# A second Sturm sweep with 32 points a partition instead of 128, and a parabola through four values in place of a secant through two

### What is the reference?

```python
def _L0_gnn_ref(features, A, W1, b1, W2, b2):
    deg = jnp.sum(A, axis=0) + jnp.sum(A, axis=1) - jnp.diagonal(A)
    d_inv_sqrt = jnp.where(deg > 0, jax.lax.rsqrt(deg), 0.0)
    L = jnp.diag(deg) - A
    L_norm = d_inv_sqrt[:, None] * L * d_inv_sqrt[None, :]
    _, U = jnp.linalg.eigh(L_norm)
    agg = jnp.einsum('mn,bnd->bmd', U.T, features)
    h = jax.nn.relu(agg @ W1 + b1)
    out = h @ W2 + b2
    return jnp.einsum('nm,bmd->bnd', U, out)
...
h = jnp.maximum(_layernorm(x), 0.0)          # x: (32, 256, 128), adj: (256, 256)
x = x + _L0_gnn_ref(h, adj, W1, b1, W2, b2)
h = jnp.maximum(_layernorm(x), 0.0)
x = x + _L1_gnn_ref(h, adj, ...)             # two graph products, then LSTMs over windows of 1 to 4
```

### Which lines change?

The second sweep evaluates 32 points a partition, eight for each eigenvalue. Six of these span the coarse cell in five fine cells, and one lies beyond each end of it. TensorE and ScalarE handle eight of the narrow rows at a time, so a piece has 256 columns in place of 512. At the end of the sweep the polynomial's values at four points around the crossing are collected, scaled by the largest of them, and the root of a parabola through them gives the position in the cell. For that ScalarE takes one square root, in its program ahead of the loop that starts the spectral layer.

```diff
@@ -43,9 +43,9 @@
     LANES = N // ROWS
     BLK = STEPS // 2
     NCH = BLK // CH
-    WIDTH = (64, 128)
-    PTS = max(WIDTH)
-    FINE = PTS // LANES
+    WIDTH = (64, 32)
+    PTS = 128
+    FINE = WIDTH[1] // LANES
     SPAN = 4.0
     SWEEPS = len(WIDTH)
     WY_LAST = 2 * NCH * SWEEPS - 1
@@ -143,7 +143,7 @@
         uvs = tmp[:].rearrange("p r (i w) -> p (r i) w", w=PTS)
-        size = sb("size", [P, 2, LANES]); frac = sb("frac", [P, LANES])
+        near = sb("near", [P, 4, LANES]); diff = sb("diff", [P, 3, LANES]); disc = sb("disc", [P, 2, LANES]); root_in = sb("root_in", [P, 2, LANES]); root_at = sb("root_at", [P, 2, LANES]); peak = sb("peak", [P, LANES]); bend = sb("bend", [P, LANES]); slope = sb("slope", [P, LANES]); dips = sb("dips", [P, LANES]); parity = sb("parity", [P, 1]); frac = sb("frac", [P, LANES])
         rc_flat = RC[:].rearrange("p n j -> p (n j)")
 
         dl4, q4, r4, gam, delta, aa, bb, zl, zr = (o_rows[:, i:j] for i, j in (
...
@@ -203,7 +203,7 @@
             return 32 + (j + 1) % 4
 
         PER = 2 * NCH
-        pieces = [sum(16 * WIDTH[m // PER] // 512 for m in range(n) if m % PER != PER - 1) for n in range(SWEEPS * PER + 1)]
+        pieces = [sum(16 // min(8, 512 // WIDTH[m // PER]) for m in range(n) if m % PER != PER - 1) for n in range(SWEEPS * PER + 1)]
 
         def halves(t):
             return t.rearrange("p (b n) -> p b n", b=NB)
@@ -283,7 +283,7 @@
             for t, val in ((NG, 0.0), (RC, -1.0), (V, 0.0), (sgn, 1.0)):
                 g.memset(t[:], val).then_inc(S["consts"], 1)
             g.memset(eps_col[:], EPS).then_inc(S["consts"], 1)
-            g.iota(fine[:], pattern=[[1, FINE]], base=0, channel_multiplier=0, allow_small_or_imprecise_dtypes=True).then_inc(S["consts"], 1)
+            g.iota(fine[:], pattern=[[1, FINE]], base=-1, channel_multiplier=0, allow_small_or_imprecise_dtypes=True).then_inc(S["consts"], 1)
 
             g.iota(junk2[:].rearrange("p b (q a r) -> p (b q) a r", a=2, r=ROWS), pattern=[[2 * ROWS, LANES], [0, 2], [2, ROWS]], base=1 - N, channel_multiplier=0, allow_small_or_imprecise_dtypes=True).then_inc(S["consts"], 1)
 
@@ -569,14 +569,16 @@
                     if n + 1 < 2 * (s + 1) * NCH:
                         if n >= 2:
                             act.wait_ge(S["sweep_ps"], n - 1)
-                        g, i = 512 // w, pieces[n]
+                        g, i = min(8, 512 // w), pieces[n]
                         for q in range(2):
                             for c in range(o, o + 8, g):
                                 act.wait_ge(S["sum_ps"], i + 1)
-                                a(chg[:, q, c:c + g, 0:w], bank[6 + i % 2][:].rearrange("p (i w) -> p i w", w=w), ACT.Abs).then_inc(S["abs_ready"], 1)
+                                a(chg[:, q, c:c + g, 0:w], bank[6 + i % 2][:, 0:g * w].rearrange("p (i w) -> p i w", w=w), ACT.Abs).then_inc(S["abs_ready"], 1)
                                 i += 1
                 act.wait_ge(S["ends_ps"], 2 * s + 1)
                 a(down[:, :, 0:w], bank[6][:, 0:2 * w].rearrange("p (i w) -> p i w", w=w), ACT.Copy).then_inc(S["down_cp"], 1)
+            act.wait_ge(S["disc_ready"], 1)
+            a(disc[:, 1], disc[:, 0], ACT.Sqrt).then_inc(S["disc_root"], 1)
             for c in range(PAIRS + 1):
                 if c < PAIRS:
                     act.wait_ge(S["hT_ps"], c + 1)
@@ -777,20 +779,20 @@
                     pe.wait_ge(S["sign_consts"], 2)
                 elif n % 2 == 0:
                     pe.wait_ge(S["sgn_carry"], n // 2)
-                g, i = 512 // w, pieces[n]
+                g, i = min(8, 512 // w), pieces[n]
                 for q in range(2):
                     for o in range(8 * (n % 2), 8 * (n % 2) + 8, g):
                         if i >= 2:
                             pe.wait_ge(S["abs_ready"], i - 1)
-                        mm(bank[6 + i % 2][:], identb[:], sgn[:, q, o:o + g, 0:w], start=True, stop=False)
-                        mm(bank[6 + i % 2][:], identb[:], sgn[:, q, o + 1:o + g + 1, 0:w], start=False, stop=True).then_inc(S["sum_ps"], 1)
+                        mm(bank[6 + i % 2][:, 0:g * w], identb[:], sgn[:, q, o:o + g, 0:w], start=True, stop=False)
+                        mm(bank[6 + i % 2][:, 0:g * w], identb[:], sgn[:, q, o + 1:o + g + 1, 0:w], start=False, stop=True).then_inc(S["sum_ps"], 1)
                         i += 1
 
             def total(n, w, first=False, done=True):
-                g = 512 // w
+                g = min(8, 512 // w)
                 for q in range(2):
                     for o in range(8 * (n % 2), 8 * (n % 2) + 8, g):
-                        last = mm(bank[0][:], folds, chg[:, q, o:o + g, 0:w], start=(first and q == 0 and o == 8 * (n % 2)), stop=False)
+                        last = mm(bank[0][:, 0:g * w], folds, chg[:, q, o:o + g, 0:w], start=(first and q == 0 and o == 8 * (n % 2)), stop=False)
                 if first:
                     last = mm(bank[0][:, 0:w], folds, offs[:].to_broadcast([P, w]), start=False, stop=False)
                 if done:
@@ -1042,6 +1044,8 @@
                 link(stt(out=A[:, b], in0=ident[:, b], scalar=rs[:, b:b + 1], in1=adj_sb[:, b], op0=ALU.mult, op1=ALU.subtract))
                 ins = stt(out=A[:, b], in0=A[:, b], scalar=dinv[:, b:b + 1], in1=drow[:], op0=ALU.mult, op1=ALU.mult)
             ins.then_inc(S["lap_rdy"], 1)
+            link(v.tensor_reduce(parity[:], ident[:, 0, 1:P:2], AX.X, ALU.add))
+            link(ts(parity[:], parity[:], 2.0, -1.0, ALU.mult, ALU.add))
             dve.wait_ge(S["lt_rdy"], 1)
             link(tt(A[:], A[:], halves(bank[2][:]), ALU.add))
             ts(A[:], A[:], 0.5, None, ALU.mult).then_inc(S["half_upd"], 1)
@@ -1184,7 +1188,7 @@
                     link(ts(lam[:, 0:w], grid[:], step, bnd[:, 3:4], ALU.mult, ALU.add))
                 else:
                     f = w // LANES
-                    step = step / (f - 1)
+                    step = step / (f - 3)
                     by_lane = lam[:, 0:w].rearrange("p (q i) -> p q i", q=LANES)
                     link(stt(out=by_lane, in0=fine[:, 0:f].unsqueeze(1).to_broadcast([P, LANES, f]), scalar=step,
                              in1=lo[:].unsqueeze(2).to_broadcast([P, LANES, f]), op0=ALU.mult, op1=ALU.add))
@@ -1280,7 +1284,7 @@
                 tt(m0, m4, m2, ALU.mult)
                 total = shift_sum[:, 0:w]
                 dve.wait_ge(S["sweep_ps"], 2 * (s + 1) * NCH)
-                v.tensor_reduce(total, bank[0][:].rearrange("p (g i) -> p i g", i=w), AX.X, ALU.add).then_inc(S["sweep_used"], 1)
+                v.tensor_reduce(total, bank[0][:, 0:w * min(8, 512 // w)].rearrange("p (g i) -> p i g", i=w), AX.X, ALU.add).then_inc(S["sweep_used"], 1)
                 dve.wait_ge(S["sweep_used"], s + 1)
                 link(stt(out=total, in0=m3, scalar=0.0, in1=total, op0=ALU.is_gt, op1=ALU.subtract, reverse1=True))
                 link(stt(out=total, in0=m0, scalar=0.0, in1=total, op0=ALU.is_gt, op1=ALU.add))
@@ -1292,31 +1296,57 @@
                     tt(ind0, ind0, ind1, ALU.subtract).then_inc(S["loc_in"], 1)
                     dve.wait_ge(S["loc_ps"], 1)
                     found = bank[7][:].rearrange("p (q i) -> p q i", q=LANES)
-                    link(tt(junk3, found[:, :, 0:w], tau_col[:].unsqueeze(2).to_broadcast([P, LANES, w]), ALU.is_lt))
-                    link(v.tensor_reduce(cnt[:], junk3, AX.X, ALU.add))
+                    link(tt(junk3[:, :, 0:w], found[:, :, 0:w], tau_col[:].unsqueeze(2).to_broadcast([P, LANES, w]), ALU.is_lt))
+                    link(v.tensor_reduce(cnt[:], junk3[:, :, 0:w], AX.X, ALU.add))
                     link(tt(cnt[:], cnt[:], found[:, :, w], ALU.mult))
                     link(stt(out=cnt[:], in0=found[:, :, w + 1], scalar=float(w), in1=cnt[:], op0=ALU.mult, op1=ALU.add))
                 else:
-                    by_q = by_lanes(m4)
-                    ends_p = rc_flat[:, 0:2 * w].rearrange("p (e q i) -> p e q i", e=2, q=LANES)
-                    under = by_lanes(rc_flat[:, 2 * w:3 * w])
-                    crossing = by_lanes(rc_flat[:, 3 * w:4 * w])[:, :, 0:f - 1]
+                    by_q, c = by_lanes(m4), f - 3
+                    around = rc_flat[:, 0:4 * LANES * c].rearrange("p (e q i) -> p e q i", e=4, q=LANES)
+                    under = by_lanes(rc_flat[:, 2 * PTS:2 * PTS + w])
+                    crossing = rc_flat[:, 3 * PTS:3 * PTS + LANES * c].rearrange("p (q i) -> p q i", q=LANES)
                     link(tt(under, by_lanes(total), tau_col[:].unsqueeze(2).to_broadcast([P, LANES, f]), ALU.is_lt))
-                    mark(tt(crossing, under[:, :, 0:f - 1], under[:, :, 1:f], ALU.subtract))
+                    mark(tt(crossing, under[:, :, 1:c + 1], under[:, :, 2:c + 2], ALU.subtract))
                     n_cross = n_link[0]
                     mark(v.tensor_reduce(cnt[:], under, AX.X, ALU.add))
                     n_cnt = n_link[0]
                     dve.wait_ge(S["dve_link"], n_cross)
```

(46 more changed lines are left out.)

### What does the profiler show before the change?

The page is one execution under the profiler, slowest core; times in us unless marked ns, Lnnn a source line. Parts: engine busy times, 40 slices in busy tenths (PEclk is TensorE's granted clock), DMA queues, the critical chain, the costliest instruction groups (busy, mean ns, idle before and its releaser), DMA issues.

```text
span 1459.8 us, 24303 instructions
## 1 busy us (share of the span) xinstructions
PE 1220.2 (84%) x5807; PEld 994.5 (68%) x5811; DVE 1162.2 (80%) x5726; ACT 724.5 (50%) x2655; POOL 304.1 (21%) x1498
## 2 busy tenths in 40 slices
PE   6888999999996667777729756649999999999998
PEld 4677777777775555555526522627797789999997
DVE  7999999999889999888899999976832455555655
ACT  2444444455554445533324344502244878877676
POOL 5233333333333333333310000020000011010100
PEclk9999999999999999999999887869999999999999
DMA  7000000000000000000000000000000000001001
GB/s 188 1 1 1 2 1 1 1 1 1 1 1 1 1 1 1 1 1 1 1 0 1 1 1 0 1 0 1 1 1 1 1 1 1 1 1 30 14 18 59
DMA packets 23396, 12.58 MB, mean 9 GB/s; under 512 B 5075, under 2 KB 22230, under 8 KB 23254
## 3 DMA queue, kind: packets, MB, share of 16 engines
q1 hardware_dynamic: 23254, 11.03, 2.8%
HBM read 6.83 MB, written 4.19 MB: 8 GB/s over the span
## 4 chain that ended last, share of the span: by engine, by line
PE 48%; DVE 38%; issue 8%; ACT 6%; DMA 0%; DVEq 0%
PE bank L898 9%; PE bank L900 5%; PE bank L907 5%; DVE A L1130 5%; PE pair L720 5%; PE bank L724 4%; PE bank L727 4%; ACT tm L496 3%; DVE A L1120 3%; PE pair L898 3%; DVE RC L1216 3%; DVE zc L1124 2%; DVE O L1224 2%; PE bank L709 2%; DVE NG L1089 2%
## 5 line engine op out<-in xcount | busy, mean ns | idle before, releaser
L654 ACT ACTIVATE H<-bank,gate_b 128x128 f32<-128x128 f32 (+2 forms) x468 | 167.4, 467 | 50.7 <-PE bank L900 37.7
L724 PE MATMUL bank<-O,y 128*128 128x2 f32 x510 | 149.2, 362 | 45.1 <-DVE y L1070 43.2
L709 PE MATMUL bank<-ident,O 128*128 128x128 f32 x382 | 148.3, 457 | 42.9 <-DVE O L1110 37.4
L724 PEld LDWEIGHTS bank<-O,y 128*128 128x128 f32 x510 | 128.0, 312 | 60.7 <-DVE y L1070 55.3
L709 PEld LDWEIGHTS bank<-ident,O 128*128 128x128 f32 x382 | 60.2, 198 | 130.8 <-DVE O L1110 130.8
L898 PE MATMUL bank<-O,WlT 128*128 128x128 f32 (+1 forms) x672 | 144.8, 326 | 4.6 <-DVE O L1517 2.8
L732 PE MATMUL pair<-ident,pc 128*128 128x128 f32 x381 | 145.1, 450 | 2.8 <-DVE pc L1091 0.7
L498 ACT ACTIVATE ncp<-pc,RC 128x2 f32<-128x2 f32 (+1 forms) x254 | 72.9, 287 | 100.9 <-DVE RC L1093 100.9
L327 POOL TENSOR_TENSOR ym<-y,below 128x2 f32<-128x2 f32 (+1 forms) x254 | 49.6, 195 | 350.8 <-DVE y L1078 243.3
L1120 DVE SCALAR_TENSOR_TENSOR A<-pair,cx,A 128x254 f32<-128x254 f32 (+63 forms) x380 | 121.7, 320 | 0.3
L898 PEld LDWEIGHTS bank<-O,WlT 128*128 128x128 f32 x672 | 110.6, 190 | 16.6 <-ACT H L654 8.4
(11 more groups left out here) (466 smaller groups left out, 3213.6 us busy)
## 6 DMA issues: line engine op xcount, KB each, us to landing
X<-in_x SPq DMA_DIRECT2D x2, 2048.0 KB, 11.3
out<-X SPq DMA_DIRECT2D x32, 128.0 KB, 1.9
adj_sb<-in_adj SPq DMA_DIRECT2D x1, 256.0 KB, 2.9
W1s<-in_L_gnn_W SPq DMA_DIRECT2D x1, 64.0 KB, 9.1
W2s<-in_L_gnn_W SPq DMA_DIRECT2D x1, 64.0 KB, 3.3
Wg0s<-in_L_gnn_Wg SPq DMA_DIRECT2D x1, 64.0 KB, 3.0
Wg1s<-in_L_gnn_Wg SPq DMA_DIRECT2D x1, 64.0 KB, 2.8
Wl<-in_L_gnn_Wih SPq DMA_DIRECT2D x1, 0.5 KB, 6.7
```

The lines of the kernel that those rows point to most:

```text
L654: ins = a(gates[:, q, i, 0:n], gate_at(p, q, i), fn, bias=gate_b[:, p - 1, i:i + 1])
L709: ins = nc.tensor.transpose(xb[:, b * P:(b + 1) * P], R[:, b, k, 0:1].to_broadcast([P, P]), idf)
L724: ins = mm(sb_[:, 0:2], y[:, 1:2].to_broadcast([P, P]), R[:, 1, k, :], start=True, stop=(k >= P - 1))
```

### How fast was the old version?

| what | value |
|---|---|
| time, median of 3 runs | 1461.3 us (1461.17 to 1461.67) |
| the profiled execution's own time | 1461.48 us |
| its span in the profile | 1459.8 us |
| VectorE (DVE) busy | 1162.2 us, 80% |
| TensorE matmul (PE) busy | 1220.2 us, 84% |
| ScalarE (ACT) busy | 724.5 us, 50% |
| granted TensorE clock, mean | 0.972 |
| chain that ended last | PE 48%, DVE 38%, issue 8%, ACT 6% |

### What was expected?

VectorE was taken to pace the second sweep, with everything behind waiting for its result. Steps -39, rescaling -3, end of sweep -3.5 and parabola +4.5 gave -41 us: 1420.5 us, between 1416 and 1427.

### What happened to the run time?

Change in run time: -2.8%.

The kernel after the change takes 1419.81 us (median of 4 runs, 1419.42 to 1420.10) against 1461.24 us before: 41.4 us less, a ratio of 0.9716 with a 95% interval of 0.9699 to 0.9732.

A forecast was written before the change was run, and what follows sets the result against it.

The forecast's parts named there:

- VectorE paces the sweep, the counting engines have room: Second sweep: ScalarE's sign operation waits eight times for VectorE's recurrence, 51.5 us in all; VectorE's saving moves the end equally.
- The step at 32 points, worked out as 0.71 us from the steps at 128 and 64: VectorE's second sweep: from 1.32 and 0.91 us a step, 0.71 us at 32 points; 39 us less over 64 steps.
- Rescaling inside the sweep 3 us less: VectorE's rescaling operations inside the second sweep shrink with the points, an estimated 3 us less from the same slope.
- 3.5 us less between the last step and the four products around the crossing: Wide operations and one TensorE and ScalarE exchange behind the second sweep, 9.1 us: a quarter of the elements saves 3.5.
- The parabola 4.5 us more: From crossing products to new position: 24 dependent hops, some overlapping, and a ScalarE round trip, about 6.3 us against 1.75.
- The spectral layer's first loop starts later, at no cost: Spectral layer's first loop starts behind ScalarE's root, but VectorE's eigenvectors take far longer than the loop: no cost.
- The rival, that TensorE at its lower clock would make the products pace the chunks: Second sweep: at half clock, TensorE's products pace all eight chunks at about 11 us, giving 1466 us; chance of slower 0.02.

### Why was the prediction right?

The main cause of the 41.4 us is VectorE's recurrence in the second sweep. It went from 1.318 to 0.717 us a step, 38.5 us over 64 steps. With only VectorE's recurrence and its rescaling put back to 128 columns, and everything else left as changed, the kernel took 1461.34 us, 0.9999 of the time before. Steps and rescaling together make 41.3 us; the two other terms, 3.80 us less behind the last step and 3.35 us more for the parabola, nearly cancel.

1. *VectorE paces the sweep, the counting engines have room.* Right, and shown in both directions. With the counting by ScalarE and TensorE put back to 128 columns and the recurrence left at 32, the kernel took 1421.90 us, 2.1 us more than with both narrow, and its sweep lasted 47.96 us against 47.94. There the room was just used up: ScalarE was busy for 34.26 of 48 us, only the first of its eight sign operations still waited for VectorE, and by the end it had fallen behind. VectorE was not held up inside the sweep, only at its end, where it waited 3.02 us for the last signs.

2. *The step at 32 points, worked out as 0.71 us from the steps at 128 and 64.* Measured 0.717. The line holds on both sides: the second sweep with 64 points takes 0.92 us a step, with 16 points 0.62. Per halving the steps lose 0.40, 0.20 and 0.10 us, so by the same line (an estimate) about 0.52 us would stay however few the points are, 0.13 us for each of the four operations. This is why a quarter of the points left more than half of the time. The Trainium skill (Perfetto Trace Analysis, "Optimizing Scalar/DVE Operations") describes a data-access overhead in every VectorE instruction, about 60 ns of engine time on SBUF, and says that grouping into larger operations can help where the engine is saturated. These runs agree on the kind; their 0.13 us from start to start is about twice as much, and it is the measured one that counts here.

3. *Rescaling inside the sweep 3 us less, and 3.5 us less between the last step and the four products around the crossing, where VectorE exchanges values with TensorE and ScalarE.* Measured 2.8 and 3.80.

4. *The parabola 4.5 us more.* This term was mis-sized: the way from the products to the position grew by 3.35 us, from 1.75 to 5.10 us, not to 6.3. The forecast took 24 dependent hops at 0.22 us (5.3 us), which leaves about 1.0 us for the overlapping operations and the round trip to ScalarE. The size of a hop was right; their number and the round trip were put too high. Between the first of the four products and the new position the chain has 20 hops from one VectorE operation to the next, 4.59 us in all or 0.23 us each (most of those on four elements 0.20 us), and the operation behind the root starts 0.51 us after the one that releases the root. That is in the timeline of VectorE and ScalarE:

```profile
873.70 0.17 DVE L1338 TENSOR_SCALAR disc<-disc 128x4 f32<-128x4 f32 x1
...
873.90 0.20 ACT L581 ACTIVATE disc<-disc 128x4 f32<-128x4 f32 x1 [6.15 <-DVE disc L1338]
...
874.21 0.16 DVE L1341 TENSOR_TENSOR root_in<-slope,disc 128x4 f32<-128x4 f32 x1 [0.28 <-ACT disc L581]
```

No reload of a function table shows on this path: the root starts 0.20 us after the start of the operation before it and takes 0.20 us. The chain does lie on the path: with the secant in its place the kernel took 1416.06 us, 3.75 us less.

5. *The spectral layer's first loop starts later, at no cost.* Right: from the new position to TensorE's next start it is 50.22 us with the root ahead of the loop and 50.25 us without it.

6. *The rival, that TensorE at its lower clock would make the products pace the chunks.* The clock did fall late in the sweep: it was 0.90 and 0.84 of full speed in two stretches of 10 us in which TensorE was busy for 6.4 and 6.1 us, and 0.58 in the next. That it fell is not new: over the whole sweep it was 0.81 before the change and 0.84 after. A product of eight matmuls took 3.62 us at the low clock instead of 1.89; but a chunk lasts 8 x 0.717 = 5.7 us, and VectorE stayed busy for 9.96 of the 10 us. So in these late chunks the rival did not come true. In the early chunks, which hold more of the products, the clock may be what kept it away: TensorE was busy for 8.28 of 10 us at full clock there. At the cost of a product at the low clock (3.62 against 1.89 us) that would be some 16 us, an estimate by which such a chunk takes about 9 us, more than VectorE's 5.7 but less than the 10.6 us (8 x 1.32) before the change. No run shows those chunks at the low clock. An early and the late window, and the late product, in the kernel after:

```profile
825.00:835.00 10.00, 8.28 (x41) 7.09 (x42) 10.00 (x57) 4.73 (x12) 0.00 (x0) 1.00 0.00 0
...
855.00:865.00 10.00, 8.50 (x27) 5.97 (x25) 9.96 (x57) 3.84 (x9) 0.00 (x0) 0.58 0.00 1
```

```profile
855.34 3.62 PE L674 MATMUL bank<-VT,RT 128*128 128x256 f32 x8
```

A granted clock of 0.58 of full speed is mostly the lower level, 1.2 GHz. With the counting put back to 128 columns the clock over the sweep was 0.98 instead of 0.84, and the sweep took the same time.

The span fell by 42.2 us, 1.2 us more than the forecast's 41: 1.15 us from the parabola, 0.3 us from the exchange and 0.44 us because the second sweep began earlier in the profiled run, less 0.7 us from the steps and the rescaling. The earlier start is spread between executions: in four further runs with the same first sweep that step began between 818.16 and 818.69 us, before the change at 818.17. The medians fell by 41.4 us. That the total came so close is partly luck, as errors of opposite sign met: the cost of the parabola was put 1.15 us too high, and the saving in the steps and the rescaling 0.7 us too high.

### What carries over to other kernels?

When one engine issues a chain of small dependent operations, read the pace from the starts at two sizes: the slope gives what fewer elements save, the intercept what only fewer operations could save. Here 128, 64, 32 and 16 points cost 1.32, 0.92, 0.72 and 0.62 us a step, so a method that gets by with fewer points pays even with 3.35 us of extra arithmetic at the end, but each further halving of the points takes half as much off a step. (These runs measure time; how exact the eigenvalues are with each method is not shown here.) Narrowing the work of the engines that wait anyway (ScalarE, TensorE) was worth 2.1 us here, and what it gained lay in the last exchange, not in the sweep.

### What did the runs show of the hardware that was not expected?

A single operation of POOL (GpSimd) costs about 1.1 us of the exchange behind the second sweep, before the change as well as after. POOL adds two SBUF tiles of 128x512 (L364) as soon as ScalarE has delivered the last product, and the VectorE operation that starts just after it ends together with it, within 0.14 us. First the kernel before, then after:

```profile
910.31 1.63 POOL L364 TENSOR_TENSOR PmT<-O,ident 128x512 f32<-128x512 f32 x1 [98.55 <-ACT O L515]
...
910.72 1.36 DVE L1262 TENSOR_TENSOR RC<-O 128x128 f32<-128x128 f32 x1
```

```profile
867.32 1.27 POOL L364 TENSOR_TENSOR PmT<-O,ident 128x512 f32<-128x512 f32 x1 [55.80 <-ACT O L515]
867.33 1.29 DVE L1269 TENSOR_SCALAR RC<-RC 128x32 f32<-128x32 f32 x1
```

The second of these VectorE operations has 32 elements; its neighbour of the same size (L1270) took 0.18 us. It is whichever operation comes next: with 64 points a partition in the second sweep a TENSOR_TENSOR on 64 elements took 1.29 us (882.07, behind POOL's at 882.00), and with 16 points a SCALAR_TENSOR_TENSOR on 16 elements 1.15 us (861.25, behind POOL's at 861.10). With the counting by ScalarE and TensorE put back to 128 columns, POOL's operation (871.20, 1.33 us) came at another place, and three VectorE operations with one operand in PSUM ran through it at 0.18 to 0.19 us, while the next, with both in SBUF, took 0.57 us and ended with it:

```profile
871.90 0.18 DVE L1283 TENSOR_TENSOR O<-O,bank 128x32 f32<-128x32 f32 x1
872.00 0.57 DVE L1284 TENSOR_TENSOR O<-O 128x32 f32<-128x32 f32 x1
```

The Trainium skill (SBUF — State Buffer, "SBUF: two separate sides") says that VectorE and GpSimd share a pair of SBUF ports as an exclusive lock, which a VectorE operation needs in a two-port performance mode, or with two SBUF inputs against a GpSimd operation that reads SBUF. The rows with two SBUF inputs agree with it. The stalled TENSOR_SCALAR on 32 elements has one SBUF input, and no run shows whether it ran in a two-port mode. Beside POOL's operations on 15 columns, which follow, no such block shows: after the change, VectorE operations with two SBUF inputs that started at 869.53 and 870.09 us, while POOL operations of 0.30 and 0.26 us were running, took 0.19 us each. No run here moved POOL's operation alone, so the 1.1 us are read from the traces and not measured as time.
